# One of two final sums moved to TensorE and PSUM, and a two-step product on GpSimd replaced by one VectorE instruction

## The chip, the cores and the metric

The kernel runs on one core of a Trainium2 chip. The metric is the device time of one launch in microseconds (us). PE is TensorE, PEld its weight loads, DVE is VectorE, ACT is ScalarE, POOL is GpSimd and SP is SyncE, which only issues DMAs here.

## The reference

The input x is 32 sequences of 256 tokens with 128 features in f32. The program is an attention layer, a layer norm, and a mixture-of-experts layer with 8 experts of which each token uses the best two, and at the very end

```
x = _layernorm(x + _L0_ffn_ref(x, ...), axis=-1)      # no gain, no bias: (x - mean) / sqrt(var + 1e-5)
# inside _L0_ffn_ref:  out = res + sum over the two chosen experts of weight * expert(token)
```

So for each token the last stage adds three rows of 128 numbers (what the token carried, and the outputs of its two experts), takes mean and variance over the 128, and scales and shifts the row.

## The kernel before

The work is done in four stages, one behind the other. Attention runs over 32 sequences. A short stage then plans the blocks of tokens for each expert. The expert stage runs over 71 blocks of 256 tokens and scatters its results, already weighted, into `y_scratch` in device memory: one half of it holds the first expert's result of each token, the other half the second's. Only when the last of these scatters has landed may the final stage begin.

The final stage is the one that is changed. It runs over 16 pairs of sequences (`NB // 2`), 512 tokens each, which is a tile of 128 partitions by `RT` = 4 rows of 128. Each engine has its own program for it, with the pair as its loop, and semaphores tie them together. Each engine works strictly in the order of its program. For pair c:

- SP (L449 to L458) loads both halves, `yv[:, p, 0]` and `yv[:, p, 1]`, 256 KB each, into one of four slots, three pairs ahead, and stores the finished tile `o_sb` of the pair before.
- DVE (L1628 to L1645) adds `yv[.., 0]` and `x12` (what the tokens carried; it stays in SBUF) into `acc1` at L1634, adds `yv[.., 1]` to that into `acc` at L1638, takes statistics of each of the four rows (`bn_stats`, L1642), waits for them, and combines them to mean and variance, `mv3` (`bn_aggr`, L1645). Then it goes on with the next pair. It never waits for POOL's results of recent pairs, only for slots used four pairs ago.
- POOL (L635 to L648) waits for `mv3` and makes four small results, each waiting for the one before: `ve3` = variance + 1e-5 (L642), `r3` = its power of -1/2 (L644), `mr3` = mean times `r3` (L646), and `nb3` = -`mr3` (L648).
- ACT (L1168 to L1175) waits for `nb3` and writes `o_sb` = `acc` * `r3` + `nb3`, one instruction for each of the four rows (L1174).

PE has no work in this stage. Its last work is the down projection of the last expert block (L998), which DVE reads out of PSUM at L1616. Its eight PSUM banks are free from then on. The counting semaphore `fin_dve` advances by `FIN` for each pair; `fin_pool` by 4; `fin_act` by 4. `c.n(per, k)` is the semaphore's value "per times c, plus k", `c.shift(-1)` is the pair before c, and `in_fours(engine, count, step, before, after)` runs `step` for each pair, the middle ones in a hardware loop of four, and for `after` more steps at the end.

Of the kernel before, what the change touches and what calls it, by code (L numbers as in the profile page):

```python
# [10 lines left out]
ALU = mybir.AluOpType  # L11
# [3 lines left out]
P = 128  # L15
EPS = 1e-5
# [39 lines left out]
def wait(eng, sem, value):  # L56

    if not isinstance(value, int) or value > 0:
        eng.wait_ge(sem, value)


def wait_apart(eng, sem, value, apart):

    if not isinstance(value, int) or value > 0:
        eng.wait_ge(sem, value)
        eng.sem_inc(apart)


def in_fours(eng, count, step, before=1, after=1, first=1):

    for i in range(-before, 4 * first):
        step(Item(0, i, count))
    last = (count - 1) // 4
    if first < last:
        with eng.Fori(first, last) as j:
            for off in range(4):
                step(Item(j, off, count))
    for i in range(4 * last, count + after):
        step(Item(0, i, count))


def build(nc, x, wq, wk_down, wv_down, wk_up, wv_up, wo, g1, be1, mix_w, mix_b, g2, be2, router_w, w1, b1, w2, b2, out):
    NB, T, D = x.shape
# [12 lines left out]
    BLOCKS = 2 * TOKENS // BLOCK + EXPERTS - 1  # L96
# [7 lines left out]
    with ExitStack() as ctx:  # L104
# [4 lines left out]
        def sb(name, shape, dt=F32, part=None):  # L109
            return (part or stay).enter_context(nc.sbuf_tensor(name, shape, dt))  # L110

        def sem(name):
# [4 lines left out]
        bank = [X[:, i] for i in range(4)] + R  # L117


        ident = sb("ident", [P, P])  # L120
# [130 lines left out]
        dest = sb("dest", [P, 4, 2], U32)  # L251
        yb = sb("yb", [P, 4, 2, D])
        yv = sb("yv", [P, 4, 2, RT, D])
        acc1 = sb("acc1", [P, RT, D])
        acc = sb("acc", [P, 4, RT, D])
        st3 = sb("st3", [P, 2, RT, 6])
        mv3 = sb("mv3", [P, 4, RT, 2])
        ve3 = sb("ve3", [P, RT])
        r3 = sb("r3", [P, 4, RT])
        mr3 = sb("mr3", [P, RT])  # L260
        nb3 = sb("nb3", [P, 4, RT])
        o_sb = sb("o_sb", [P, 4, RT, D])

# [5 lines left out]
                 "plan_dve fold_pe fold_act fold_dve apart_pool apart_pe apart_dve apart_sp "  # L269
                 "xb_in0 xb_in1 xb_in2 xb_in3 t_done zt_done zt_lo_done w1_hi_moved up_done silu_done "  # L270
                 "down_done y_read y_scaled dest_done y_sent0 y_sent1 y_sent2 y_sent3 "
                 "yv_in0 yv_in1 yv_in2 yv_in3 fin_dve fin_pool fin_act o_out0 o_out1 o_out2 o_out3").split()
        S = {n: sem(n) for n in names}
        xq_in = [S["xq_in0"], S["xq_in1"]]
        xr_in = [S["xr_in0"], S["xr_in1"]]
# [20 lines left out]
        silu_done, down_done, y_read, dest_done = (S[n] for n in "silu_done down_done y_read dest_done".split())  # L296
        y_scaled, zt_lo_done, w1_hi_moved = S["y_scaled"], S["zt_lo_done"], S["w1_hi_moved"]
        fold_pe, fold_act, fold_dve = S["fold_pe"], S["fold_act"], S["fold_dve"]
        fin_dve, fin_pool, fin_act = (S[n] for n in "fin_dve fin_pool fin_act".split())

        A_DVE, A_POOL, B_DVE, B_POOL = 5, 6, 6, 5

        R_DVE = 27
        FIN = 2 + 2 * RT
        QUEUED = 16 * 2 * RT
        PLAN = 15
        SET_DVE = 17
# [63 lines left out]
        def _(sp):  # L371
# [77 lines left out]
            def step(i):  # L449
                c, p = i.shift(3), i.shift(3).slot  # L450
                if c.exists():
                    wait(sp, fin_dve, c.n(FIN, 2 - 4 * FIN))
                    for k in range(2):
                        sp.dma_start(yv[:, p, k], y_t[c.n(1)][:, k]).then_inc(yv_in[p], 16)
                c, p = i.shift(-1), i.shift(-1).slot
                if c.exists():
                    wait(sp, fin_act, c.n(RT, RT))
                    sp.dma_start(pair_t[c.n(1)], o_sb[:, p]).then_inc(o_out[p], 16)  # L458
# [7 lines left out]
        def _(pool):  # L466
# [39 lines left out]
            def wait(eng, sem, value):  # L506
                wait_apart(eng, sem, value, S["apart_pool"])
# [127 lines left out]
            def step(i):  # L635
                c, p = i, i.slot
                if c.exists():
                    wait(pool, fin_dve, c.n(FIN, FIN))

                    wait(pool, fin_act, c.n(RT, -3 * RT))  # L640
                    wait(pool, fin_pool, c.n(4))
                    pool.tensor_scalar(ve3[:], mv3[:, p, :, 1], EPS, None, ALU.add, ALU.bypass).then_inc(fin_pool, 1)  # L642
                    wait(pool, fin_pool, c.n(4, 1))
                    pool.tensor_tensor(r3[:, p], ve3[:], half_neg[:, 0:RT], ALU.pow).then_inc(fin_pool, 1)  # L644
                    wait(pool, fin_pool, c.n(4, 2))
                    pool.tensor_tensor(mr3[:], mv3[:, p, :, 0], r3[:, p], ALU.mult).then_inc(fin_pool, 1)  # L646
                    wait(pool, fin_pool, c.n(4, 3))
                    pool.tensor_scalar(nb3[:, p], mr3[:], -1.0, None, ALU.mult, ALU.bypass).then_inc(fin_pool, 1)  # L648

            in_fours(pool, NB // 2, step, before=0, after=0)  # L650

# [2 lines left out]
        def _(pe):  # L654
# [357 lines left out]

            in_fours(pe, BLOCKS, step, before=2, after=1)


        @block.scalar
        def _(act):
# [150 lines left out]
            def step(i):  # L1168
                c, p = i, i.slot
                if c.exists():  # L1170
                    wait(act, fin_pool, c.n(4, 4))
                    wait(act, o_out[p], c.uses(ring=4) - 16)
                    for t in range(RT):
                        nc.scalar.activation(o_sb[:, p, t], acc[:, p, t], ACT.Identity, bias=nb3[:, p, t:t + 1],  # L1174
                                             scale=r3[:, p, t:t + 1]).then_inc(fin_act, 1)  # L1175
# [5 lines left out]
        def _(dve):  # L1181
# [191 lines left out]
            def step(b):  # L1373
                even = b.parity == 0
                maxes(b, 1)
                subtract(b, 1)
                second_stats(b.shift(-4))
                latents(b.shift(-2))
                if even:
                    route(b.pair_shift(-3), 2, 17)  # L1380
                else:
                    route(b.pair_shift(-3), 20, R_DVE)

                maxes(b.shift(1), 0)
                subtract(b.shift(1), 0)
                reciprocals(b.shift(-1))
                second_norm(b.shift(-3), b)
                first_norm(b.shift(-2), b)
                router(b.shift(-4), b)
                first_stats(b.shift(-2))  # L1390
                if even:
                    route(b.shift(1).pair_shift(-3), 17, 20)
                else:
                    route(b.shift(1).pair_shift(-3), 0, 2)
# [230 lines left out]
            in_fours(dve, BLOCKS, step, before=2, after=1)  # L1625


            def step(i):  # L1628
                c, p = i, i.slot
                if not c.exists():  # L1630
                    return
                wait(dve, yv_in[p], c.uses(32, ring=4))
                wait(dve, fin_dve, c.n(FIN, 2 - FIN))
                v.tensor_tensor(acc1[:], yv[:, p, 0], x12[:, bass.ds(c.n(RT), RT), :], ALU.add).then_inc(fin_dve, 1)  # L1634

                wait(dve, fin_act, c.n(RT, -3 * RT))
                wait(dve, fin_dve, c.n(FIN, 1))
                v.tensor_tensor(acc[:, p], acc1[:], yv[:, p, 1], ALU.add).then_inc(fin_dve, 1)  # L1638
                wait(dve, fin_dve, c.n(FIN, 2))
                wait(dve, fin_pool, c.n(4, -12))  # L1640
                for t in range(RT):
                    v.bn_stats(st3[:, i.parity, t], acc[:, p, t]).then_inc(fin_dve, 1)  # L1642
                wait_apart(dve, fin_dve, c.n(FIN, 2 + RT), S["apart_dve"])
                for t in range(RT):
                    v.bn_aggr(mv3[:, p, t], st3[:, i.parity, t]).then_inc(fin_dve, 1)  # L1645

            in_fours(dve, NB // 2, step, before=0, after=0)


# [22 lines left out]
```

## Time and profile before

| | |
|---|---|
| median of 3 runs | 817.37 us (817.17 to 818.77) |
| profiled execution, its own time | 820.94 us |
| its span in the profile | 818.9 us |
| PE busy | 693.3 us, 85% |
| DVE busy | 618.4 us, 76% |
| ACT busy | 520.1 us, 64% |
| POOL busy | 480.6 us, 59% |
| final stage, first DVE instruction to end of span | 764.9 to 818.9 us |

The shares are averages over all four stages. PE has the highest share, but in the final stage it has none. For a change in the final stage only the rows of the final stage count: what each engine does there in the course of one pair, and which of them has no idle time.

### The profile page before, as it was taken

Reading aid. Unit: us, or ns where it says so; the run is one execution under the profiler, and the core shown is the slowest. Engines: PE = TensorE matmul, PEld = TensorE weight load, DVE = VectorE, ACT = ScalarE, POOL = GpSimd, SP = SyncE. Lnnn points to the kernel's source line nnn. Section 1 sums busy time; section 2 is a strip of 40 time slices with the busy share of each in tenths; the row PEclk is TensorE's granted clock in tenths of the full one; section 3 lists DMA queues with packets and bytes.
Section 4 is the critical chain, followed back from the end, with each engine's and each line's share of the span. In section 5 each row is a group of like instructions: output and inputs, shape, how many; then the busy total and the mean of one; then the engine's idle time right before and its main releaser. Section 6 shows DMA issues by size and latency. Waiting matters only on the chain.

```text
span 818.9 us, 28673 instructions
## 1 busy us (share of the span) xinstructions
PE 693.3 (85%) x8227; PEld 615.5 (75%) x8228; DVE 618.4 (76%) x2179; ACT 520.1 (64%) x1289; POOL 480.6 (59%) x695
## 2 busy tenths in 40 slices
PE   5789999999999999999998742999999999998000
PEld 4577888888888788787886631999999999998000
DVE  2446788999998999999988865677777777776585
ACT  1457777777777777777775131766666666664155
POOL 2001535777777777777777664355555555556475
PEclk9889999999999999999999555999999999999555
DMA  5012324322122222212122113222222222221585
GB/s 136 14 35 59 113 63 116 110 77 76 48 73 62 62 59 64 72 51 73 50 62 66 55 40 106 68 76 78 70 77 77 72 73 72 68 81 44 175 265 176
DMA packets 78074, 65.84 MB, mean 80 GB/s; under 512 B 20019, under 2 KB 64542, under 8 KB 78008
## 3 DMA queue, kind: packets, MB, share of 16 engines
q1 hardware_dynamic: 69368, 47.95, 21.4%
q0 software_dynamic: 8640, 17.06, 6.4%
q8 instruction: 34, 0.56, 0.3%
q14 instruction: 32, 0.26, 0.1%
HBM read 41.04 MB, written 24.84 MB: 80 GB/s over the span
## 4 chain that ended last, share of the span: by engine, by line
PE 44%; POOL 28%; issue 18%; DVE 4%; POOLq 2%; ACT 2%; DMA 1%; SPq 0%; DVEq 0%; ACTq 0%
PE bank L998 15%; POOL queue_scratch L530 7%; PE scores L987 4%; PE scores L986 4%; PE scores L988 4%; POOL rs L540 3%; PE bank L727 3%; POOL r L548 2%; POOL r L644 2%; POOL x L569 2%; POOL x L576 2%; PE bank L974 2%; POOL x1c L579 2%; PE scores L702 2%; PE bank L742 1%
## 5 line engine op out<-in xcount | busy, mean ns | idle before, releaser
L628 POOL DMA_INDIRECT y_scratch<-yb,dest x142 | 138.0, 972 | 118.9 <-DVE gate_b L1600 93.9
L1155 ACT ACTIVATE hT<-scores,b_cur 128x256 f32<-128x256 f32 x284 | 111.2, 474 | 74.6 <-PE scores L988 73.6
L1034 ACT ACTIVATE probsT<-bank 128x512 f32<-128x512 f32 x192 | 113.3, 608 | 49.3 <-PE bank L727 49.3
L998 PE MATMUL bank<-w_sb,hT 128*128 x1136 | 138.3, 275 | 0.0
L998 PEld LDWEIGHTS bank<-w_sb,hT 128*128 128x128 f32 x1136 | 132.3, 192 | 0.0
L727 PE MATMUL bank<-ident,diff 128*128 128x128 f32 x768 | 118.3, 284 | 1.0 <-ACT ys L1060 1.0
L1221 DVE TENSOR_REDUCE negm<-scores 128x4 f32<-128x1024 f32 x64 | 78.2, 1222 | 34.9 <-PE scores L712 34.8
L727 PEld LDWEIGHTS bank<-ident,diff 128*128 128x128 f32 x768 | 84.7, 142 | 20.3 <-issue 12.5
L1044 ACT ACTIVATE diff<-scores,negm 128x256 f32<-128x256 f32 (+1 forms) x256 | 86.9, 432 | 6.5 <-DVE negm L1222 6.4
L986 PE MATMUL scores<-zT_hi,w_cur 128*128 128x256 f32 x284 | 86.3, 304 | 0.0
L987 PE MATMUL scores<-zT_lo,w_cur 128*128 128x256 f32 x284 | 80.5, 283 | 0.0
L988 PE MATMUL scores<-zT_hi,w_cur 128*128 128x256 f32 x284 | 80.1, 282 | 0.0
L530 POOL DMA_INDIRECT queue_scratch<-rows_all,slots x64 | 65.5, 1023 | 21.3 <-issue 20.0
L530 POOL DMA_INDIRECT queue_scratch<-stage,slots x64 | 65.7, 1026 | 20.6 <-issue 20.6
L565 POOL TENSOR_TENSOR cen<-a_sb,mv 128x256 f32<-128x256 f32 x29 | 18.0, 621 | 101.2 <-DVE mv L1267 95.5
L1606 DVE CAST w_cur<-w_sb 128x512 fp32r x71 | 32.2, 453 | 50.6 <-issue 30.2
L742 PE MATMUL bank<-probsT,v_sb 128*32 128x256 f32 (+1 forms) x1024 | 66.6, 332 | 1.5 <-DVE logits L1256 1.2
L746 PE MATMUL bank<-probsT,ones_col 128*32 128x256 f32 (+1 forms) x1024 | 65.0, 326 | 0.0
L702 PE MATMUL scores<-k_sb,q_sb 32*128 32x256 f32 x512 | 46.4, 430 | 14.3 <-ACT diff L1044 12.3
L1060 ACT COPY ys<-bank 128x512 f32<-128x512 f32 x64 | 38.6, 603 | 29.1 <-PE bank L746 28.2
L987 PEld LDWEIGHTS scores<-zT_lo,w_cur 128*128 128x128 f32 x284 | 54.7, 192 | 0.0
L986 PEld LDWEIGHTS scores<-zT_hi,w_cur 128*128 128x128 f32 x284 | 54.4, 192 | 0.2 <-ACT w_cur L1164 0.2
(226 smaller groups left out, 1700.5 us busy)
## 6 DMA issues: line engine op xcount, KB each, us to landing
xb<-queue_scratch SPq DMA_DIRECT2D x71, 132.0 KB, 2.1
rec_bc<-recips_scratch SPq DMA_DIRECT2D x128, 64.0 KB
yv<-y_scratch SPq DMA_DIRECT2D x32, 256.0 KB, 3.1
xq<-in_L_attn_x SPq DMA_DIRECT2D x32, 128.0 KB, 2.4
xr<-in_L_attn_x SPq DMA_DIRECT2D x32, 128.0 KB, 2.4
w_sb<-in_L_ffn_w SPq DMA_DIRECT2D x16, 256.0 KB, 3.2
out<-o_sb SPq DMA_DIRECT2D x16, 256.0 KB, 2.5
y_scratch<-yb,dest POOLq DMA_INDIRECT x142
```

Source lines behind the costliest of these rows:

```text
L530: pool.indirect_dma_start(out=queue_d, out_offset=bass.IndirectOffsetOnAxis(ap=slots[:, q.parity, k, t:t + 1], axis=0), in_=row, in_offset ...
L628: pool.indirect_dma_start(out=y_d, out_offset=bass.IndirectOffsetOnAxis(ap=dest[:, p, m:m + 1], axis=0), in_=yb[:, p, m, :], in_offset=Non ...
L727: ins = tr(o[:, r * P:(r + 1) * P], diff[:, g, r, at:at + P], ident[:])
L742: mm(o[LAT * r:LAT * (r + 1), at:T], v_sb[:, p, n, g, :], pt, start=first, stop=not first, skip_group_check=True)
L986: mm(o, hi, zT_hi[:, p], start=True, stop=False)
L987: mm(o, hi, zT_lo[:, p], start=False, stop=False)
L988: ins = mm(o, lo, zT_hi[:, p], start=False, stop=True)
L998: ins = mm(bank[4 + p][:, m * P:(m + 1) * P], hT[:, p, f, m * P:(m + 1) * P], w2_sb[:, bass.ds(e, 1), f, :].rearrange("p e d -> p (e d)"), ...
L1034: nc.scalar.activation(probsT[:, g, f].rearrange("p r k -> p (r k)"), ring(f"f{f}", g, c)[:], ACT.Exp).then_inc(exp_done, 1)
L1044: ins = nc.scalar.activation(diff[:, g, r, at:at + n], X[:, r, at:at + n], ACT.Identity, bias=negm[:, g, t, r:r + 1])
L1155: nc.scalar.activation(hT[:, p, f, :], bank[2 * p + f // 2][:, (f % 2) * BLOCK:(f % 2 + 1) * BLOCK], ACT.Silu, bias=b1_cur[:, p, f:f + 1]) ...
L1221: v.tensor_reduce(negm[:, g, 1], X[:, :, 0:T], axis=AX.X, op=ALU.max, negate=True)
```

## The change

The first sum moves from DVE to PE. A matrix product with the identity copies its operand, and two products that accumulate in the same PSUM bank add their operands: first `x12`, then `yv[.., 0]`, each 128 rows by 512 columns in f32. Four banks are used in turn (`bank[p]`, p is the pair's slot). DVE now makes one sum per pair, of the bank and `yv[.., 1]`, and waits for PE before it. `acc1` and `mr3` are gone.

POOL now makes `ve3` and `r3` only. DVE makes `nb3` = (mean * -1) * `r3` in one instruction, in a new helper `shift_of`. It stands in DVE's program for pair c-1 behind the sum of pair c and ahead of the statistics of pair c, and it waits for POOL's `r3` of pair c-1. ACT waits for `nb3` from DVE instead of POOL. SP frees a slot of `yv` when the sum that is now the only one is done (`1 - 4 * FIN` in place of `2 - 4 * FIN`). DVE's `bn_aggr` gets one more wait, for a `nb3` of three pairs ago.

```diff
-        FIN = 2 + 2 * RT
+        FIN = 1 + 2 * RT
@@ sync
-                    wait(sp, fin_dve, c.n(FIN, 2 - 4 * FIN))
+                    wait(sp, fin_dve, c.n(FIN, 1 - 4 * FIN))
@@ gpsimd
                     wait(pool, fin_dve, c.n(FIN, FIN))
+                    pool.tensor_scalar(ve3[:], mv3[:, p, :, 1], EPS, None, ALU.add, ALU.bypass).then_inc(fin_pool, 1)
+                    wait(pool, fin_pool, c.n(2, 1))
                     wait(pool, fin_act, c.n(RT, -3 * RT))
-                    wait(pool, fin_pool, c.n(4))
-                    pool.tensor_scalar(ve3[:], mv3[:, p, :, 1], EPS, None, ALU.add, ALU.bypass).then_inc(fin_pool, 1)
-                    wait(pool, fin_pool, c.n(4, 1))
                     pool.tensor_tensor(r3[:, p], ve3[:], half_neg[:, 0:RT], ALU.pow).then_inc(fin_pool, 1)
-                    wait(pool, fin_pool, c.n(4, 2))
-                    pool.tensor_tensor(mr3[:], mv3[:, p, :, 0], r3[:, p], ALU.mult).then_inc(fin_pool, 1)
-                    wait(pool, fin_pool, c.n(4, 3))
-                    pool.tensor_scalar(nb3[:, p], mr3[:], -1.0, None, ALU.mult, ALU.bypass).then_inc(fin_pool, 1)
@@ tensor
+            wait(pe, y_read, BLOCKS)
+
+            def step(i):
+                c, p = i, i.slot
+                if c.exists():
+                    o = bank[p]
+                    if c.shift(-4).exists():
+                        wait(pe, fin_dve, c.n(FIN, 1 - 4 * FIN))
+                    mm(o, ident[:], x12[:, bass.ds(c.n(RT), RT), :].rearrange("p t d -> p (t d)"), start=True, stop=False)
+                    wait(pe, yv_in[p], c.uses(32, ring=4))
+                    mm(o, ident[:], yv[:, p, 0].rearrange("p t d -> p (t d)"), start=False, stop=True).then_inc(fin_pe, 1)
+
+            in_fours(pe, NB // 2, step, before=0, after=0)
@@ scalar
-                    wait(act, fin_pool, c.n(4, 4))
+                    wait(act, fin_shift, c.n(1, 1))
@@ vector
+            def shift_of(c):
+                if c.exists():
+                    p = c.slot
+                    wait(dve, fin_pool, c.n(2, 2))
+                    v.scalar_tensor_tensor(nb3[:, p], mv3[:, p, :, 0], -1.0, r3[:, p], ALU.mult, ALU.mult
+                                           ).then_inc(fin_shift, 1)
+
             def step(i):
                 c, p = i, i.slot
                 if not c.exists():
+                    shift_of(c.shift(-1))
                     return
                 wait(dve, yv_in[p], c.uses(32, ring=4))
-                wait(dve, fin_dve, c.n(FIN, 2 - FIN))
-                v.tensor_tensor(acc1[:], yv[:, p, 0], x12[:, bass.ds(c.n(RT), RT), :], ALU.add).then_inc(fin_dve, 1)
-
+                wait(dve, fin_pe, c.n(1, 1))
                 wait(dve, fin_act, c.n(RT, -3 * RT))
+                v.tensor_tensor(acc[:, p], bank[p].rearrange("p (t d) -> p t d", t=RT), yv[:, p, 1], ALU.add
+                                ).then_inc(fin_dve, 1)
+                shift_of(c.shift(-1))
                 wait(dve, fin_dve, c.n(FIN, 1))
-                v.tensor_tensor(acc[:, p], acc1[:], yv[:, p, 1], ALU.add).then_inc(fin_dve, 1)
-                wait(dve, fin_dve, c.n(FIN, 2))
-                wait(dve, fin_pool, c.n(4, -12))
                 for t in range(RT):
                     v.bn_stats(st3[:, i.parity, t], acc[:, p, t]).then_inc(fin_dve, 1)
-                wait_apart(dve, fin_dve, c.n(FIN, 2 + RT), S["apart_dve"])
+                wait_apart(dve, fin_dve, c.n(FIN, 1 + RT), S["apart_dve"])
+                wait_apart(dve, fin_shift, c.n(1, -3), S["apart_dve"])
                 for t in range(RT):
                     v.bn_aggr(mv3[:, p, t], st3[:, i.parity, t]).then_inc(fin_dve, 1)
 
-            in_fours(dve, NB // 2, step, before=0, after=0)
+            in_fours(dve, NB // 2, step, before=0, after=1)
```

## Rows read from the trace of the kernel before

**Rows 1.** The page's slices (20.5 us each): PE's busy tenths, granted TensorE clock.
```profile
PE   5789999999999999999998742999999999998000
PEclk9889999999999999999999555999999999999555
```
**Rows 2.** Timeline, one pair of the final stage: start us, us, engine line op [idle before]
```profile
778.65 0.38 DVE L1645 BATCH_NORM_AGGREGATE mv<-st 128x2 f32<-128x6 f32 x4 [0.16 <-DVE st L1642]
...
779.69 0.69 DVE L1638 TENSOR_TENSOR acc<-acc,yv 128x512 f32<-128x512 f32 x1
779.91 0.57 POOL L648 TENSOR_SCALAR nb<-mr 128x4 f32<-128x4 f32 x1 [0.20 <-POOL mr L646]
...
780.51 1.65 ACT L1174 ACTIVATE o_sb<-acc,nb,r 128x128 f32<-128x128 f32 x4 [1.15 <-POOL nb L648]
780.66 0.23 POOL L642 TENSOR_SCALAR ve<-mv 128x4 f32<-128x4 f32 x1 [0.19 <-POOL nb L648]
781.07 1.04 POOL L644 TENSOR_TENSOR r<-ve,half_neg 128x4 f32<-128x4 f32 x1 [0.18 <-POOL ve L642]
781.45 0.38 DVE L1645 BATCH_NORM_AGGREGATE mv<-st 128x2 f32<-128x6 f32 x4 [0.16 <-DVE st L1642]
```
**Rows 3.** Timeline, the first pair and the start of the second.
```profile
764.93 0.69 DVE L1634 TENSOR_TENSOR acc<-yv,x 128x512 f32<-128x512 f32 x1 [9.61 <-DMA yv<-y_scratch]
765.66 0.69 DVE L1638 TENSOR_TENSOR acc<-acc,yv 128x512 f32<-128x512 f32 x1
766.38 0.87 DVE L1642 BATCH_NORM_STATS2 st<-acc 128x6 f32<-128x128 f32 x4
767.41 0.38 DVE L1645 BATCH_NORM_AGGREGATE mv<-st 128x2 f32<-128x6 f32 x4 [0.16 <-DVE st L1642]
767.71 0.66 DVE L1634 TENSOR_TENSOR acc<-yv,x 128x512 f32<-128x512 f32 x1
767.99 0.48 POOL L642 TENSOR_SCALAR ve<-mv 128x4 f32<-128x4 f32 x1 [7.62 <-DVE mv L1645]
```
**Rows 4.** Timeline, the end of the last pair.
```profile
810.51 0.38 DVE L1645 BATCH_NORM_AGGREGATE mv<-st 128x2 f32<-128x6 f32 x4 [0.16 <-DVE st L1642]
...
812.17 0.23 POOL L642 TENSOR_SCALAR ve<-mv 128x4 f32<-128x4 f32 x1 [0.19 <-POOL nb L648]
...
814.46 1.65 ACT L1174 ACTIVATE o_sb<-acc,nb,r 128x128 f32<-128x128 f32 x4 [0.80 <-POOL nb L648]
```
**Rows 5.** Timeline, planning stage: root on POOL, its product on DVE, ScalarE behind.
```profile
480.01 0.72 POOL L596 TENSOR_TENSOR r<-ve,half_neg 128x2 f32<-128x2 f32 x1 [0.90 <-DVE ve L1429]
480.76 0.16 DVE L1435 SCALAR_TENSOR_TENSOR nb<-mv,r 128x2 f32<-128x2 f32 x1 [1.04 <-POOL r L596]
480.84 0.36 DVE L1443 SCALAR_TENSOR_TENSOR logits<-bank,r,rb 128x8 f32<-128x8 f32 x2
...
480.96 0.88 ACT L1119 ACTIVATE rows_all<-x,nb,r 128x128 f32<-128x128 f32 x2 [1.36 <-DVE nb L1435]
```
**Rows 6.** Timeline, f32 matmuls at half clock (two records for one product).
```profile
466.87 1.91 PE L905 MATMUL scores<-wvo,ylT 128*128 128x128 f32 x8
...
468.58 0.57 PE L869 MATMUL bank<-ident,x 128*128 128x128 f32 x2
```
**Rows 7.** Windows: us, PE, PEld, DVE, ACT, POOL busy, PEclk, DMA share, GB/s.
```profile
760.00:765.00 5.00, 0.00 (x0) 0.00 (x0) 0.07 (x1) 0.00 (x0) 0.37 (x1) 0.50 0.42 129
```
**Rows 8.** The same columns, early attention and the expert stage's first microseconds.
```profile
39.00:42.30 3.30, 1.94 (x22) 1.59 (x26) 0.51 (x2) 2.76 (x8) 0.00 (x0) 1.00 0.13 38
42.30:45.70 3.40, 3.40 (x37) 2.95 (x30) 2.46 (x4) 0.60 (x1) 0.00 (x0) 0.50 0.01 2
45.70:49.10 3.40, 3.40 (x45) 2.37 (x43) 0.39 (x2) 2.94 (x8) 0.00 (x0) 1.00 0.00 0
```
**Rows 9.** Groups by line and form, DVE sums of 128x256: PSUM operand, then SBUF only.
```profile
L1616 DVE TENSOR_TENSOR yb<-bank,b_bc 128x256 f32<-128x256 f32 x71 | 30.2, 425 | 15.1 <-issue 11.2 <-PE bank L998 2.1
...
L1412 DVE TENSOR_TENSOR x<-x 128x256 f32<-128x256 f32 x4 | 1.7, 422 | 0.1
```

More of the change, by code:

```diff
@@ L253, in build @@
         yv = sb("yv", [P, 4, 2, RT, D])
-        acc1 = sb("acc1", [P, RT, D])
         acc = sb("acc", [P, 4, RT, D])
@@ L259, in build @@
         r3 = sb("r3", [P, 4, RT])
-        mr3 = sb("mr3", [P, RT])
         nb3 = sb("nb3", [P, 4, RT])
@@ L271, in build @@
                  "down_done y_read y_scaled dest_done y_sent0 y_sent1 y_sent2 y_sent3 "
-                 "yv_in0 yv_in1 yv_in2 yv_in3 fin_dve fin_pool fin_act o_out0 o_out1 o_out2 o_out3").split()
+                 "yv_in0 yv_in1 yv_in2 yv_in3 fin_pe fin_dve fin_shift fin_pool fin_act o_out0 o_out1 o_out2 o_out3").split()
         S = {n: sem(n) for n in names}
@@ L298, in build @@
         fold_pe, fold_act, fold_dve = S["fold_pe"], S["fold_act"], S["fold_dve"]
-        fin_dve, fin_pool, fin_act = (S[n] for n in "fin_dve fin_pool fin_act".split())
+        fin_pe, fin_dve, fin_shift, fin_pool, fin_act = (
+            S[n] for n in "fin_pe fin_dve fin_shift fin_pool fin_act".split())
         A_DVE, A_POOL, B_DVE, B_POOL = 5, 6, 6, 5
         R_DVE = 27
-        FIN = 2 + 2 * RT
+        FIN = 1 + 2 * RT
         QUEUED = 16 * 2 * RT
```

## The prediction

> **What bounds the kernel now.** I read the page's slices first. PE is busy nearly all the time until shortly before the last two slices and not at all in them, and its granted clock there is half, 1.2 GHz [rows 1]. The final stage is therefore no matter of PE, and the time of the whole is the time until the last scatter has landed, which the change doesn't touch, plus the final stage. So the second view is the timeline of that stage. It starts with DVE's first sum at 764.93 us, released by the landing of `yv` [rows 3], and ends with the span at 818.9, 54 us later.
>
> In the timeline of one pair the reader should look for the engine with no idle time. DVE's `bn_aggr` come every 2.80 us, at 778.65 and 781.45 [rows 2]; DVE is idle only for the 0.16 us in which it waits for its own statistics. POOL is no better off: `ve` starts 0.19 us behind the `nb` of the pair before, which is only the release. Its four small instructions with their three waits fill the same 2.8 us [rows 2]. Both are full. ACT has 1.15 us to spare and PE all of it. From the first pair to the last DVE needs (810.51 - 767.41) / 15 = 2.87 us per pair, the 0.07 over the typical 2.80 being a few hiccups [rows 3, 4].
>
> What matters for the change is the shape of the dependence. Today it runs one way: DVE makes `mv3`, POOL makes the root from it, ACT scales. DVE never waits for POOL's recent results. A full POOL costs nothing but a lag at the end: the last `bn_aggr` ends at 810.51 + 0.38 = 810.89, but POOL takes it up at 812.17, and ACT starts at 814.46, 3.57 us behind DVE [rows 4]. ACT's 1.65 and the last store follow: 816.11 to 818.9 is 2.80. From the end of DVE's last `bn_aggr` to the end of the span it is 8.02 us.
>
> **The change part by part.**
>
> *The sum that leaves DVE.* It takes away one instruction of 0.69 with its gap, 0.73 us per pair (764.93 to 765.66) [rows 3]. Taken alone DVE would need 2.80 - 0.73 = 2.07, plus what is added below.
>
> *The sum that stays* reads PSUM in place of a second SBUF operand. For 128x256 a sum with a PSUM operand takes 425 ns and one from SBUF alone 422 [rows 9], so I take 0.69 for 128x512 and 0.72 until the next instruction starts, as now (765.66 to 766.38) [rows 3]. The Trainium skill, in "VectorE: DVE Perf Modes", the section on the TRN2 errata, speaks against this part: its table charges an instruction from PSUM 120 fixed cycles where one from SBUF has 58. By an estimate from that page it would be 62 cycles, 65 ns, more per pair. The trace has 3 ns, and it decides.
>
> *The two products that leave POOL* take 2.80 - 0.41 (`ve` to `r`, 780.66 to 781.07) - 1.04 - 0.19 = 1.16 us off each of POOL's pairs [rows 2]. POOL then needs 0.41 + 1.04 + 0.19 = 1.64 per pair and waits for DVE in each. At the end the lag of 3.57 falls to: release 0.20 (767.79 to 767.99) [rows 3], `ve` to `r` 0.41, `r` 1.04 [rows 2], release of DVE 0.03, the product 0.16, release of ACT 0.04, as in the planning stage, where the same three steps stand behind each other (480.01 + 0.72 to 480.76, 480.92 to 480.96) [rows 5]. That is 1.88, so the end gains 3.57 - 1.88 = 1.69 us.
>
> *The new wait on DVE.* This is the part that decides. `shift_of` of pair c-1 stands in DVE's program behind the sum of pair c and ahead of its statistics, and waits for POOL's root of pair c-1. That root can only start when DVE's `bn_aggr` of pair c-1 is done. Behind the waiting instruction are queued the four `bn_stats` and four `bn_aggr` of pair c, and on these waits POOL's next root. So a ring is closed, with nothing but the sum of 0.7 us inside the time of waiting. From the end of one pair's last `bn_aggr` to the next one's: release of POOL 0.20, `ve` to `r` 0.41, `r` 1.04, release of DVE 0.03, from the product to the first `bn_stats` 0.13 (between the 0.08 of 480.76 to 480.84 and its whole 0.16) [rows 2, 3, 5], `bn_stats` to `bn_aggr` 1.03 (766.38 to 767.41), `bn_aggr` 0.38 [rows 3]. That is 3.22. The added second wait and semaphore instruction ahead of `bn_aggr` stand in no row. I bound them by 0 and by the whole gap of 0.16 that today's wait there leaves, and take 0.07. The ring is 3.29 us against 2.87, and DVE stands idle for over 0.8 us in each.
>
> *Whether POOL is held up in the ring.* In today's trace POOL's small instructions stretch when they meet DVE's two-operand sums: `ve` at 767.99 takes 0.48 instead of 0.23, ending 0.10 behind the sum that ends at 768.37, and `nb` at 779.91 ends at 780.48, 0.10 behind the sum from 779.69 to 780.38 [rows 2, 3]. In the changed kernel `ve` always falls under a sum. If that sum stretches it too, the ring grows by 0.25 to 3.54. If it doesn't, it stays 3.29. No row has a small POOL instruction under a sum with a PSUM operand, so both are kept. I take 3.29 because a sum that reads one operand from PSUM asks SBUF for one stream less. The Trainium skill says just that, in "SBUF — State Buffer", the section Who interferes with whom: two SBUF inputs of a DVE instruction shut out a GpSimd instruction that reads SBUF, one input doesn't. By that rule it is 3.29; by today's stretching carried over it is 3.54. The trace agrees with the first half of the rule (the 0.48), and has nothing on the second.
>
> *PE.* Its first product, of `x12`, can run as soon as the last block is out of PSUM and costs nothing. The second must wait for the first `yv`, and the clock is then at half [rows 7]. At that clock four products of 128 columns take 1.71 us from the first start to the next line's (466.87 to 468.58), 0.43 each, and one alone takes 0.57, so 0.14 beside its columns [rows 6]. For 512 columns it is 4 x 0.43 + 0.14 = 1.85, and with 0.05 for the release the first sum of DVE starts at 766.85. From there 0.72 + 1.03 + 0.38 + 0.07 give the first `mv3` at 769.05, against 767.79: 1.26 us later. This is not hidden, as nothing else could run. After that PE needs 2 x 1.71 = 3.42 per pair at half clock and 1.71 at full clock. At full clock the ring covers it. At half clock it is 0.13 longer than the ring and would set the pace. PE will be at work without a break when the ring starts. In early attention the stretch from 42.3 to 45.7, in which PE was busy throughout at half clock, is followed by full clock, and the one from 39.0 to 42.3, in which it was busy for 1.94 of 3.30 us, by half clock [rows 8]. So I expect it to rise and possibly to fall and rise again, with PE, which may run up to three pairs ahead, hidden after the second pair. That second pair comes at PE's pace: 3.42 + 0.12 for the product that now stands ahead of its statistics, 3.54, which is 0.25 over the ring.
>
> *SP's queue.* The slot of `yv` comes free with a sum that still comes within the pair, and the landing has three pairs' time. ACT's 1.65 fit into 3.3. Both cost nothing; if the loads were late, DVE's waits would show it.
>
> *The sum.* First pair +1.26. Fifteen rings 15 x 3.29 = 49.35, +0.25 for the second pair, +0.3 for hiccups (now 15 x 0.07 = 1.1, of which the new idle time hides most) = 49.90 against 15 x 2.873 = 43.10, so +6.80. End -1.69. Together +6.37 us. The profiled execution would go from 820.94 to 827.3, its span from 818.9 to 825.3. It lies 3.6 us over the median of the runs, so the forecast for the median is 817.37 + 6.4 = 823.8 us.
>
> **The rivals.** *PE sets the pace* at 1.2 GHz throughout. Then the last sum starts at 766.85 + 15 x 3.42 = 818.15, its `mv3` is there 2.33 later, at 820.5, and 8.02 - 1.69 = 6.33 behind it the span ends: 826.8, +7.9, 825.3 us. For it: the clock that is at half when it starts. [...]
>
> *POOL held up by the sum*: 15 x 0.25 = 3.75 more, 827.5 us. For it: the two stretched instructions. Against: PSUM operand.
>
> *DVE's wait for the root is short*, the other side. The place is that one wait, its price 15 times what the ring is over 2.87, and it decides at a ring of (43.1 + 1.69 - 1.26) / 15 = 2.90 us: 0.39 less than my sum. If the root were there when the sum of the next pair is done, DVE would need 2.07 + 0.13 + 0.07 = 2.27 per pair, and the kernel would win 15 x 0.60 + 1.69 - 1.26 = 9.4 us: 808.0. For that the 1.68 us from `mv3` to the root's release would have to fit in the 0.64 that the sum leaves. The records of POOL's root say 1.04 by itself, so only records that overstate it would do. At a ring between 2.80 and 3.00 there would be no measurable change.
>
> *The change doesn't do what it says*: DVE's wait could be for an older root. But `c.shift(-1).n(2, 2)` is the second count of the pair just before, whose `ve` waits for all eight counts of its statistics.
>
> **How the numbers follow.** Ring at 3.29: 0.58, 823.8 us. PE's pace: 0.15, 825.3. POOL held up: 0.14, 827.5. A short wait or none: 0.09 in all, 0.05 of it faster and 0.04 within what can be measured. The rest of 0.04 is a stage that meets something slower still. The ring without the extra wait and with the product at 0.08 is 3.17, 1.8 us less: 822.0. Its hiccups may be less and the first release shorter, so the low end is 821.0; the high end is 828.0, past the held-up POOL. Measurements of this kernel can tell about 0.2%, 1.6 us, from no change. Slower by over that: 0.91. Within: 0.04. Faster: 0.05.
>
> **What would show each step.** In the changed profile DVE should be idle for 0.8 to 1.0 us per pair, ended by POOL's root, ahead of the new product. `bn_aggr` should come every 3.3 us. `ve` should take 0.23 throughout (0.48 or so: POOL is held up). The sum from PSUM should take 0.69. If DVE's idle time ends with PE's product instead, PE sets the pace, and the clock's column should say 0.50. The lag from the last `bn_aggr` to ACT should be about 1.9. The prediction is wrong if the pairs come faster than 3 us.

## The result, and the profile after

In the first comparison the changed kernel takes 830.54 us (828.28 to 830.62, 4 runs) against 818.07 before (817.17 to 820.75, 4 runs). The ratio is 1.0138, 95% interval 1.0115 to 1.0160: slower, by 12.5 us on the medians. Two more comparisons of the same two kernels, below, gave 827.1 against 818.9 and 826.46 against 818.51: ratios 1.0091 (1.0060 to 1.0122) and 1.0097 (1.0081 to 1.0113), 8 us. The profiled execution of the changed kernel took 828.28 us, its span is 826.1.

The page's slices of the changed kernel, to be set beside [rows 1]:

```profile
PE   5789999999999999999996744999999999995851
...
PEclk9999999999999999999999555999999999998896
```

PE now has work in the last slices, and its clock there is mostly full. The stage is longer nevertheless. The timeline of one pair in the middle of the stage answers to [rows 2]:

```profile
784.30 0.38 DVE L1660 BATCH_NORM_AGGREGATE mv<-st 128x2 f32<-128x6 f32 x4 [0.33 <-DVE st L1656]
784.60 0.69 DVE L1651 TENSOR_TENSOR acc<-scores,yv 128x512 f32<-128x512 f32 x1
784.88 0.22 POOL L639 TENSOR_SCALAR ve<-mv 128x4 f32<-128x4 f32 x1 [1.91 <-DVE mv L1660]
785.10 0.41 SPq L457 DMA_DIRECT2D out<-o_sb  x1
785.45 1.03 POOL L642 TENSOR_TENSOR r<-ve,half_neg 128x4 f32<-128x4 f32 x1 [0.34 <-POOL ve L639]
...
786.50 0.16 DVE L1640 SCALAR_TENSOR_TENSOR nb<-mv,r 128x4 f32<-128x4 f32 x1 [1.22 <-POOL r L642]
786.60 0.87 DVE L1656 BATCH_NORM_STATS2 st<-acc 128x6 f32<-128x128 f32 x4
...
787.80 0.38 DVE L1660 BATCH_NORM_AGGREGATE mv<-st 128x2 f32<-128x6 f32 x4 [0.33 <-DVE st L1656]
```

The ring can be read off line by line: `bn_aggr` 0.38, release 0.20, `ve` to `r` 0.57, `r` 1.03, release 0.02, product to statistics 0.10, statistics to `bn_aggr` 1.20, together 3.50 us. DVE is idle for 1.22 us ahead of the product and the record says for whom: POOL's root. POOL in turn is idle for 1.91 us, for DVE's `mv`. Two engines that wait for each other in turn are both idle for a good part of each pair. The waits of the whole stage say the same:

```profile
POOL ve L639 <- DVE mv L1660: 37.2, 16, 9.2
...
DVE nb L1640 <- POOL r L642: 18.0, 16, 1.8
DVE acc L1651 <- PE scores L1019: 12.7, 2, 11.9
```

DVE waits for POOL in all 16 pairs and for PE in the first two alone. The first pairs answer to [rows 3]:

```profile
764.02 2.07 PE L1019 MATMUL scores<-yv,ident 128*128 128x512 f32 x2 [9.18 <-DMA yv<-y_scratch]
...
766.20 0.69 DVE L1651 TENSOR_TENSOR acc<-scores,yv 128x512 f32<-128x512 f32 x1 [11.92 <-PE scores L1019]
...
767.95 0.38 DVE L1660 BATCH_NORM_AGGREGATE mv<-st 128x2 f32<-128x6 f32 x4 [0.15 <-DVE st L1656]
...
770.53 1.02 PE L1017 MATMUL scores<-x,ident 128*128 128x512 f32 x2
...
774.27 0.38 DVE L1660 BATCH_NORM_AGGREGATE mv<-st 128x2 f32<-128x6 f32 x4 [0.15 <-DVE st L1656]
774.57 0.66 DVE L1651 TENSOR_TENSOR acc<-scores,yv 128x512 f32<-128x512 f32 x1
774.85 0.23 POOL L639 TENSOR_SCALAR ve<-mv 128x4 f32<-128x4 f32 x1 [1.71 <-DVE mv L1660]
...
775.26 1.04 POOL L642 TENSOR_TENSOR r<-ve,half_neg 128x4 f32<-128x4 f32 x1 [0.18 <-POOL ve L639]
```

Here, ahead of the hardware loop, the gap ahead of `bn_aggr` is 0.15 and not 0.33, and the one ahead of `r` 0.18 and not 0.34. The ring is 3.14 to 3.16 there. `wait` issues nothing where its count is not above zero, so the first four pairs skip the wait for an old `nb3` ahead of `bn_aggr` and the one for ScalarE between `ve` and `r`. The first product of `yv` takes 2.07 us at half clock. The last pair answers to [rows 4]:

```profile
819.31 0.38 DVE L1660 BATCH_NORM_AGGREGATE mv<-st 128x2 f32<-128x6 f32 x4 [0.27 <-DVE st L1656]
819.89 0.22 POOL L639 TENSOR_SCALAR ve<-mv 128x4 f32<-128x4 f32 x1 [1.82 <-DVE mv L1660]
820.39 1.03 POOL L642 TENSOR_TENSOR r<-ve,half_neg 128x4 f32<-128x4 f32 x1 [0.28 <-POOL ve L639]
821.45 0.16 DVE L1640 SCALAR_TENSOR_TENSOR nb<-mv,r 128x4 f32<-128x4 f32 x1 [1.76 <-POOL r L642]
821.65 1.65 ACT L1182 ACTIVATE o_sb<-acc,nb,r 128x128 f32<-128x128 f32 x4 [1.70 <-DVE nb L1640]
```

The last four pairs stand behind the loop, where the counts are constants: the two gaps are 0.27 and 0.28 here. From the end of the last `bn_aggr` to ACT it is now 821.65 - 819.69 = 1.96 us, against 3.57.

To compare kernels free of what happens in the stages ahead I take the length of the final stage from DVE's last reading of a down projection (L1616 before, started at 754.25; L1624 after, 753.23) to the end of the span. The table holds it for all profiles; the mean pair is from the first to the last `bn_aggr`, over 15.

| kernel | final stage, us | mean pair, us | median of runs, us | against before (95%) |
|---|---|---|---|---|
| before | 64.7 and 64.5 | 2.87 | 818.1 to 818.9 | |
| changed | 72.9, 73.0, 72.8 | 3.42 | 830.5, 827.1, 826.5 | 1.0138, 1.0091, 1.0097 |
| e1 two waits out of the ring | 69.5 | 3.21 | 823.62 | 1.0068 (1.0045 to 1.0091) |
| e2 PE's sum alone | 61.6 | 2.63 | 815.44 | 0.9963 (0.9947 to 0.9979) |
| e3 the product on DVE alone | 78.1 | 3.87 | 832.04 | 1.0153 (1.0127 to 1.0179) |
| e4 product behind the statistics | 60.6 | 2.62 | 815.5 | 0.9956 (0.9931 to 0.9982) |
| e5 PE kept at work | 71.7 | 3.42 | 826.54 | 1.0084 (1.0051 to 1.0117) |
| e6 two more waits | 75.4 | 3.59 | 830.64 | 1.0128 (1.0084 to 1.0172) |
| e8 e4 and e5 | 60.5 | 2.67 | 813.58 | 0.9940 (0.9928 to 0.9953) |
| e10 one load per pair | 56.6 | 2.41 | 812.1 | 0.9913 (0.9889 to 0.9937) |

### The profile page after: what moved, and what is told of

Same layout as the page of the kernel before. It is cut to its first block, busy times and chain, and to the rows that moved or that the text cites. A ratio compares the mean times of both kernels' runs of the same rounds, so it can differ in the third digit from the quotient of the medians.

```text
span 826.1 us, 28720 instructions
## 1 busy us (share of the span) xinstructions
PE 725.5 (88%) x8291; PEld 626.3 (76%) x8292; DVE 607.9 (74%) x2179; ACT 520.0 (63%) x1289; POOL 466.5 (56%) x663
## 4 chain that ended last, share of the span: by engine, by line
PE 49%; POOL 22%; issue 16%; DVE 7%; ACT 2%; POOLq 2%; DMA 1%; DVEq 0%; SPq 0%; ACTq 0%
PE bank L992 15%; POOL queue_scratch L529 6%; PE scores L980 4%; PE scores L981 4%; PE scores L982 4%; PE bank L721 4%; POOL rs L539 2%; PE scores L696 2%; PE bank L736 2%; PE bank L968 2%; POOL r L642 2%; PE bank L740 2%; POOL r L547 2%; POOL x L575 2%; POOL x L568 2%
## 5 line engine op out<-in xcount | busy, mean ns | idle before, releaser
L721 PEld LDWEIGHTS bank<-ident,diff 128*128 128x128 f32 x768 | 84.3, 142 | 20.4 <-issue 12.7
L1182 ACT ACTIVATE o_sb<-acc,nb,r 128x128 f32<-128x128 f32 x64 | 26.3, 482 | 46.5 <-DVE nb L1640 46.5
```

The source lines that it names most:

```text
L721: ins = tr(o[:, r * P:(r + 1) * P], diff[:, g, r, at:at + P], ident[:])
```

## The experiments

Theory A is the ring: DVE waits for POOL's root of the pair before, and POOL's next root for DVE's statistics behind that wait. Its rivals are that PE and its clock set the pace (C), and, for the part by which the ring came out longer than forecast, that fulfilled waits cost nothing (B).

**e1_waits_out: two fulfilled waits taken out of the ring.**

```diff
 @@ gpsimd
+                    wait(pool, fin_act, c.n(RT, -3 * RT))
                     wait(pool, fin_dve, c.n(FIN, FIN))
 ...
                     wait(pool, fin_pool, c.n(2, 1))
-                    wait(pool, fin_act, c.n(RT, -3 * RT))
 @@ vector
+                wait(dve, fin_shift, c.n(1, -3))
                 wait(dve, yv_in[p], c.uses(32, ring=4))
 ...
-                wait_apart(dve, fin_shift, c.n(1, -3), S["apart_dve"])
                 for t in range(RT):
                     v.bn_aggr(mv3[:, p, t], st3[:, i.parity, t]).then_inc(fin_dve, 1)
```

> The changed kernel with two waits taken out of the ring: POOL's wait for ScalarE stands ahead of ve (where it stood before the change) instead of between ve and r, and DVE's wait for an old nb3 stands ahead of the sum instead of ahead of bn_aggr. Theory A (the ring DVE, POOL, DVE sets the pace, and a wait that is long fulfilled still costs its 0.16 to 0.18 us in it, inside the hardware loop): the gap from ve to r falls from 0.34 to 0.18 and the one ahead of bn_aggr from 0.33 to 0.15, the ring in the loop from 3.50 to about 3.16, and the kernel wins 8 x 0.34 + 0.5 = 3.2 us on the changed one. Theory B (fulfilled waits cost nothing, the gaps are something else of the loop): no change, within 1 us. Theory C (PE's pace or clock is what costs): no change.

Timeline of the same stretch of e1:

```profile
785.82 0.38 DVE L1660 BATCH_NORM_AGGREGATE mv<-st 128x2 f32<-128x6 f32 x4 [0.15 <-DVE st L1657]
786.16 0.69 DVE L1652 TENSOR_TENSOR acc<-scores,yv 128x512 f32<-128x512 f32 x1
786.39 0.23 POOL L640 TENSOR_SCALAR ve<-mv 128x4 f32<-128x4 f32 x1 [1.73 <-DVE mv L1660]
...
786.80 1.04 POOL L642 TENSOR_TENSOR r<-ve,half_neg 128x4 f32<-128x4 f32 x1 [0.18 <-POOL ve L640]
```

Both gaps are back at 0.15 and 0.18 inside the loop, and the ring is 3.17 (782.65 to 785.82). The stage is 3.4 us shorter, against 3.2 expected. The median is 3.5 below the changed kernel's 827.1 in the same comparison, but the runs overlap (822.1 to 827.2 against 825.4 to 830.0), so it is the traces that carry this reading. So B falls: a wait that was fulfilled long ago, with the semaphore instruction that goes with it, costs 0.16 to 0.18 us where its place is in a ring, with its value from a register as in this loop.

**e2_pe_sum: the first half of the change alone.** PE's program and DVE's one sum are as in the changed kernel, POOL's four steps and ACT's wait as in the kernel before, and DVE has neither the product nor the waits for it. Against the changed kernel, shortened:

```diff
 ...
-                    wait(pool, fin_act, c.n(RT, -3 * RT))
                     pool.tensor_tensor(r3[:, p], ve3[:], half_neg[:, 0:RT], ALU.pow).then_inc(fin_pool, 1)
+                    wait(pool, fin_pool, c.n(4, 2))
+                    pool.tensor_tensor(mr3[:], mv3[:, p, :, 0], r3[:, p], ALU.mult).then_inc(fin_pool, 1)
+                    wait(pool, fin_pool, c.n(4, 3))
+                    pool.tensor_scalar(nb3[:, p], mr3[:], -1.0, None, ALU.mult, ALU.bypass).then_inc(fin_pool, 1)
 @@ vector
-                shift_of(c.shift(-1))
 ...
```

> Only the first half of the change: the sum is on PE and in PSUM, POOL makes its four small results as before, and DVE waits for none of them. Theory A: no ring, and POOL sets the pace with its own chain. Its four steps are 0.41 + 1.22 + 0.40 + 0.43 = 2.46 us a pair where nothing holds them up, so the pairs come every 2.5 us against 2.87 before; the first pair is 1.3 us later, and the kernel is 4 us faster than before (about 813). Theory C (the sum on PE is what costs, by its clock or its loads): slower than before by 6 us or more, DVE waiting for PE in each pair.

```profile
785.51 0.23 POOL L641 TENSOR_SCALAR ve<-mv 128x4 f32<-128x4 f32 x1 [0.21 <-POOL nb L647]
...
785.92 1.04 POOL L643 TENSOR_TENSOR r<-ve,half_neg 128x4 f32<-128x4 f32 x1 [0.18 <-POOL ve L641]
...
787.13 0.20 POOL L645 TENSOR_TENSOR mr<-mv,r 128x4 f32<-128x4 f32 x1 [0.18 <-POOL r L643]
...
787.53 0.24 POOL L647 TENSOR_SCALAR nb<-mr 128x4 f32<-128x4 f32 x1 [0.20 <-POOL mr L645]
```

POOL's four steps take 2.47 us (783.04 to 785.51 from one `ve` to the next) against 2.80, and none is stretched: `nb` is 0.24 where it was 0.57 [rows 2]. The kernel is 3.5 us faster than before, the stage 3.1 us shorter. The loss is not in PE's part. That part is a gain, a little below the 4 us expected: POOL does not set the pace throughout. The pairs come every 2.63 us in the mean but between 2.0 and 4.0, DVE waits for PE in nine of them (16.0 us, 11.8 of it at the first) and PE for the landing of `yv`.

**e3_shift: the second half alone**, on the kernel before: both sums stay on DVE, `shift_of` stands behind them. Shortened, with POOL's and ACT's part as in the changed kernel, both moved or added waits included:

```diff
                 v.tensor_tensor(acc[:, p], acc1[:], yv[:, p, 1], ALU.add).then_inc(fin_dve, 1)
+                shift_of(c.shift(-1))
                 wait(dve, fin_dve, c.n(FIN, 2))
 ...
```

> Only the second half of the change, on the kernel before: both sums stay on DVE, POOL makes ve and r, DVE the product nb3 in the same place, behind the sums of the next pair. Theory A: the ring is there without PE: 0.20 + 0.48 (ve held up by a sum) + 0.34 + 1.04 + 0.12 + 0.87 + 0.33 + 0.38 = 3.8 us in the loop, some 3.4 outside it, against 2.87: 15 x 0.73 = 11 later, 1.7 won at the end, so 9 us slower than before (about 826). Theory C: without PE's part nothing is lost, and the end wins 1.7 us: 816.

```profile
784.47 0.38 DVE L1648 BATCH_NORM_AGGREGATE mv<-st 128x2 f32<-128x6 f32 x4 [0.33 <-DVE st L1644]
784.78 0.69 DVE L1636 TENSOR_TENSOR acc<-yv,x 128x512 f32<-128x512 f32 x1
785.04 0.51 POOL L639 TENSOR_SCALAR ve<-mv 128x4 f32<-128x4 f32 x1 [1.91 <-DVE mv L1648]
...
785.50 0.69 DVE L1640 TENSOR_TENSOR acc<-acc,yv 128x512 f32<-128x512 f32 x1
785.89 1.19 POOL L642 TENSOR_TENSOR r<-ve,half_neg 128x4 f32<-128x4 f32 x1 [0.34 <-POOL ve L639]
...
787.12 0.16 DVE L1626 SCALAR_TENSOR_TENSOR nb<-mv,r 128x4 f32<-128x4 f32 x1 [0.92 <-POOL r L642]
```

The stage is 13.4 us longer than before and the kernel 13.1 us slower, more than the 9 expected: the second sum stretches `r` too, to 1.19 here. The ring is 3.87 us in the mean where 3.6 was expected, and 0.2 of the difference is this `r`. That settles what the prediction left open, whether DVE's sums hold POOL up. The small instructions first in e3, where the sums have two SBUF operands, then in the changed kernel, where one comes from PSUM, duration in ns as least, median, most:

```profile
L639 POOL TENSOR_SCALAR ve<-mv x16: 224/474/727, 765.8 to 823.8; 128x4 f32<-128x4 f32 x16
L642 POOL TENSOR_TENSOR r<-ve,half_neg x16: 1027/1250/1351, 766.4 to 824.3; 128x4 f32<-128x4 f32 x16
```

```profile
L639 POOL TENSOR_SCALAR ve<-mv x16: 224/227/241, 768.5 to 819.9; 128x4 f32<-128x4 f32 x16
L642 POOL TENSOR_TENSOR r<-ve,half_neg x16: 1026/1032/1041, 769.0 to 820.4; 128x4 f32<-128x4 f32 x16
```

In the changed kernel `ve` starts under the sum in nearly every pair, but `r` mostly behind it (at 785.45, the sum ends at 785.29). In e4_late, below, `r` starts under such a sum too, and takes 1.04 all the same:

```profile
782.78 0.69 DVE L1653 TENSOR_TENSOR acc<-scores,yv 128x512 f32<-128x512 f32 x1 [0.26 <-PE scores L1020]
...
783.24 1.04 POOL L643 TENSOR_TENSOR r<-ve,half_neg 128x4 f32<-128x4 f32 x1 [0.18 <-POOL ve L641]
```

A sum with an operand from PSUM doesn't hold POOL up. By the rule of the Trainium skill ("SBUF — State Buffer", Who interferes with whom) it should be so, and now both halves of it have a number here: 474 and 227 ns.

**e0_again and e9_after_again: the changed kernel twice more.** No edit.

> The changed kernel once more, for a second profile. Theory A: the same ring, 3.50 us in the loop and 3.15 outside it, and a final stage of 72 to 73 us from DVE's last reading of a down projection to the end. If the half clock of PE takes part, the stage is longer in a profile with more of it, and DVE then waits for PE.

> The changed kernel a third time, with more rounds, for the size of the loss. Theory A: the final stage takes 72.9 us again, 8.2 us more than the kernel before, so the median is 8 us over that of before (827), and what goes beyond it in the first comparison (12.5 us) is scatter of the stages ahead, whose end lies between 752 and 755.5 in the profiles taken so far. If instead the median comes out 12 us over before again, a part of the loss isn't in the final stage.

The stage took 73.0 and 72.8 us, and the medians are 8.2 and 8.0 us over before. So 8 us of the loss lie in the final stage (72.9 against 64.7), and that is what repeats. What the first comparison has beyond it is not in the stage. One thing ahead of it does differ between profiles of the same kernel. These are windows at the start of the expert stage, of the changed kernel's first profile and of e0_again (the columns are those of [rows 7]):

```profile
512.20:514.80 2.60, 2.60 (x24) 2.60 (x24) 1.52 (x9) 2.60 (x9) 0.00 (x0) 0.98 0.02 6
```

```profile
512.20:514.80 2.60, 2.60 (x14) 2.60 (x14) 1.21 (x6) 2.52 (x8) 0.00 (x0) 0.50 0.19 52
```

In one the clock has risen, in the other not yet, and PE gets through 24 records or 14. In e0_again the last reading of a down projection comes at 755.08 instead of 753.23. All of these 1.85 us are there at the first such reading (517.54 against 515.69), and 1.1 of them were there ahead of this window (ACT's first `zT_hi` at 508.68 against 507.57), so its clock accounts for 0.75 at most. That such differences made the first comparison's runs long is not shown, as the three long ones have no trace. Their mean granted clock is on record, 0.945 to 0.947 against 0.951 for the profiled one, and e0_again's longest run, 830.04 us, has 0.945 as well. But another run of e0_again took 825.4 at 0.948.

**e4_late: the product behind the statistics**, with e1's two waits out of the way and one wait added on POOL that keeps `ve3` from being overwritten. The place alone, shortened:

```diff
 ...
-                shift_of(c.shift(-1))
 ...
                 for t in range(RT):
                     v.bn_aggr(mv3[:, p, t], st3[:, i.parity, t]).then_inc(fin_dve, 1)
+                shift_of(c.shift(-1))
```

> Both halves of the change, with the product nb3 of pair c-1 moved behind the bn_aggr of pair c, so that the root has a whole pair's time, and the two waits out of the way as in e1. Theory A: the ring is open. DVE needs 2.07 + 0.15 = 2.2 us a pair, POOL 1.7, so neither sets the pace; what is next is the loads of yv, three transfers of 256 KB a pair at the 300 GB/s or so of the fullest slices, 2.5 to 2.6 us. With 1.5 us lost at the first pair and 1.2 won at the end the final stage takes 60 to 61 us against 64.7: about 814, 9 us under the e1 kernel. Theory C (PE's pace or clock is what costs): still slower than before.

```profile
DVE acc L1653 <- PE scores L1020: 16.2, 9, 11.7
```

```profile
775.00:800.00 25.00, 18.25 (x37) 6.41 (x38) 18.89 (x95) 15.48 (x39) 11.68 (x19) 1.00 0.97 302
```

DVE waits for a root only once more, 1.7 us behind the last pair. The stage is 60.6 us, 8.9 below e1, which differs from it only by this place and the added wait, and at 815.5 us the kernel is faster than before (814 was expected). DVE now waits for PE in nine pairs, PE for the landing of `yv`, and the window says why: the DMA engines are busy for 0.97 of it.

**e5_warm: PE kept at work** until shortly before the first `yv` lands.

```diff
             wait(pe, y_read, BLOCKS)
+            for _ in range(10):
+                mm(bank[7][:], ident[:], x12[:, 0:RT, :].rearrange("p t d -> p (t d)"), start=True, stop=True)
```

> The changed kernel with ten products of the identity and x12 into an unused bank ahead of PE's loop, so that PE is at work until shortly before the first yv lands. Theory A: the clock is at 2.4 GHz when the first product of yv runs, it takes 1.0 instead of 2.07 us, the first sum starts 1.0 us earlier and everything behind it too; the ring stays 3.50 in the loop. Wins 1.0 us on the changed kernel (826). Theory C (the clock sets the pace of the stage): wins 3 us or more.

```profile
766.10 1.12 PE L1021 MATMUL scores<-yv,ident 128*128 128x512 f32 x2 [0.45 <-DMA yv<-y_scratch]
...
767.33 0.69 DVE L1653 TENSOR_TENSOR acc<-scores,yv 128x512 f32<-128x512 f32 x1 [10.82 <-PE scores L1021]
```

The product takes 1.12 instead of 2.07 us, and the stage is 1.2 us shorter, against 1.0 expected. The ring is unchanged at 3.50. The trace also has a stretch in which the clock fell back in mid-stage:

```profile
791.70:795.00 3.30, 3.30 (x5) 1.30 (x4) 1.74 (x10) 1.28 (x4) 1.25 (x2) 0.51 0.70 227
```

The pairs around it (start of the last `bn_aggr` records) are 3.38 and 3.51 us apart (792.77, 796.15, 799.66), as in the changed kernel's own profile (791.66, 795.04, 798.55). PE's pace and its clock cost the first pair and nothing else; C falls. The median of 826.54 doesn't by itself tell the 1.2 us from the scatter; the trace does.

**e6_more_waits: two more fulfilled waits on a constant** in the ring.

```diff
                     wait(pool, fin_pool, c.n(2, 1))
+                    wait(pool, y_scaled, 2 * BLOCKS)
+                    wait(pool, y_scaled, 2 * BLOCKS)
                     wait(pool, fin_act, c.n(RT, -3 * RT))
```

> The changed kernel with two more waits on POOL between ve and r, for a count of an earlier stage that has long been reached, each with its semaphore instruction as the others there have. Theory A (each fulfilled wait in the ring costs): 0.10 us each, the difference of 0.18 and 0.28 in the gap behind ve for one wait more on a constant; the ring grows by 0.2, the kernel loses 15 x 0.2 = 3 us on the changed one (830). Theory B (such waits cost nothing): no change.

```profile
788.53 1.03 POOL L644 TENSOR_TENSOR r<-ve,half_neg 128x4 f32<-128x4 f32 x1 [0.53 <-POOL ve L639]
```

The gap ahead of `r` grows from 0.34 to 0.53, the ring from 3.50 to 3.69 (787.20 to 790.89), the stage by 2.5 us, against 3 expected. That is about 0.1 us per wait on a constant, in nearly every one of the 15 rings. The median of 830.64 stands against a kernel before of 818.86; its ratio of 1.0128 (1.0084 to 1.0172) overlaps with the changed kernel's, so here too the trace carries the reading.

**e7_before_again: the kernel before once more.**

> The kernel before once more, for a second profile and for the scatter of the time. Expected: ratio 1.00 within 0.003. The final stage, from DVE's last reading of a down projection, takes 64.7 us again, and what differs between the profiles lies ahead of it, in stretches in which the clock is granted at half.

The ratio is 0.9991 (0.9970 to 1.0012), the stage 64.5 us.

**e8_late_warm: e4 and e5 together.**

> e4_late with the ten products of e5_warm ahead of PE's loop. Theory A: the first sum comes 1.0 us earlier, as in e5; behind it the loads set the pace as in e4, and since they start at the same time, part of the 1.0 us is waited away again. 0.3 to 1.0 us faster than e4_late, final stage 59.6 to 60.3 us, 814.5 to 815.2. If the loads aren't the bound, the whole 1.0 us stays.

The stage stays at 60.5 us, outside the 59.6 to 60.3 expected. The first sum does come earlier after the last reading (12.0 us instead of 12.7), but the loads start no sooner, and the time is waited away behind them. The median is 813.58, 0.9940 of before (0.9928 to 0.9953): the fastest kernel of the study that leaves nothing out, though what sets it apart from e4 lies within the scatter of the stages ahead.

**e10_one_load: e4 with one load of `yv` for each pair.** It leaves the first expert's result out. Of its edit against e4 only SP's part is shown; PE and DVE take the second half for both and wait for half the count.

```diff
-                    for k in range(2):
+                    for k in range(1, 2):
                         sp.dma_start(yv[:, p, k], y_t[c.n(1)][:, k]).then_inc(yv_in[p], 16)
 ...
```

> e4_late with one load of yv per pair instead of two: PE's second product takes the same half as DVE's sum, so the first expert's result is left out of the output and the second one's counted twice. Theory A (in e4_late the transfers set the pace, 2.6 us a pair for 768 KB): with 512 KB a pair DVE's own 2.2 us is the bound, the pairs come every 2.1 to 2.4 us, and the final stage falls from 60.6 to 55 or 56 us. If something else holds e4_late (PE, the hardware loop), it stays within 1.5 us of 60.6.

```profile
775.00:800.00 25.00, 20.12 (x41) 6.77 (x40) 21.17 (x107) 17.29 (x43) 13.12 (x23) 1.00 0.79 223
```

The stage falls to 56.6 us, a little above the 55 or 56 expected. The pairs come every 2.1 to 2.4 us but for the second (3.4), one of 3.1 and the last (2.6), and the DMA engines are at 0.79. So with the ring open it is the transfers that hold e4.

## Why the prediction was wrong

It forecast 823.8 us with 821.0 to 828.0, and the measured 830.54 lies outside. The direction was right, and the ring that it named is there, but a loss of 6.4 us was forecast where 12.5 was measured. Of the 6.8 us between forecast and measurement 1.8 lie in the final stage, in the terms below; 0.7 is the kernel before, whose median was 817.37 when the forecast was made and 818.07 in the comparison; the other 4.3 lie outside the stage and stay open. Point by point:

- *What bounds the kernel* held. The second profile of the kernel before has the same stage (64.5 us), and e2 shows both engines gaining when the sum leaves DVE.
- *The new wait on DVE* is the step that failed, in its size: two fulfilled waits in the ring were priced at 0.07 us together and cost 0.34. The mechanism is shown by e3 (there without PE), e2 (gone with the product) and e4 (gone when the product stands later). The ring was priced at 3.29 us and is 3.50 in the hardware loop. The terms `r`, releases, `bn_aggr` and the product came out within 0.03. Two did not: statistics to `bn_aggr` was 1.10 with an allowance of 0.07 for the added wait, and is 1.20, beyond even the 0.16 that the prediction took for its upper bound (the gap grew by 0.18; the wait is for the `nb3` of four pairs ago, not three); `ve` to `r` was 0.41, as today, and is 0.57. For the second the diff was misread: `wait(pool, fin_act, ...)` isn't new, but it was moved from ahead of `ve` to between `ve` and `r`, into the ring, and the prediction doesn't mention it.
- *The ring over the stage.* The 15 intervals took 51.36 us instead of 49.90. In e1, with the two waits out of the ring, they took 48.18, so the waits cost 3.2 us where 15 x 0.07 = 1.05 was allowed. They did not cost 15 x 0.34, as only eight of the intervals are the loop's (28.07 us); the first three, 9.48, skip both waits, and the four behind the loop, 13.81, have them on constants. The other way went the second pair: priced at PE's pace, 3.54 us, it came 3.18 behind the first, with the clock risen in the course of it.
- *The first pair* was priced at 1.26 later and came 1.56 later (15.10 us from the last reading to the end of the first `bn_aggr`, against 13.54). The product of 512 columns takes 2.07 us at half clock, not 1.85, which is most of it: the 0.14 beside the columns, from a product of 128, was too little for one of 512.
- *The end* gained 1.61 us against 1.69.
- The sum of the three is +8.21 us for the stage, against +6.37 forecast.
- *From the profile to the median.* The prediction put the changed median at 817.37 + 6.4, that is, it took the stages ahead as fixed. Their end lies anywhere from 751.2 to 755.5 us in the profiles of this study, of all kernels, and medians of four to six runs of the changed kernel came out at 830.5, 827.1 and 826.5. With 8.2 in place of 6.4 the forecast would have been 825.6, which is 1.5 and 0.9 us from the later two and 4.9 from the first. Why the first comparison shows 4.3 us more than the stage gives stays open.
- *The rivals.* POOL held up by the sum: no, `ve` is 227 ns. That the sum asks SBUF for one stream less was a good reason, and e3 shows it. PE sets the pace: no, e5 and the waits. DVE's wait is short: no, 1.22 us.
- *The granted clock* was expected to rise and possibly fall again. It rose during the second pair and stayed full for most of the stage, while PE was busy for little more than half of it (in the changed kernel 13.89 of the 25 us from 775 to 800 at a granted 1.00):

```profile
775.00:800.00 25.00, 13.89 (x28) 4.74 (x28) 14.18 (x71) 11.55 (x29) 9.19 (x16) 1.00 0.74 228
```

In the kernel before, a stretch in which PE was busy throughout, ahead of the expert stage, shows the lower level:

```profile
485.50:492.50 7.00, 7.00 (x34) 6.91 (x34) 6.08 (x19) 1.38 (x3) 5.48 (x6) 0.50 0.31 97
```

## What to carry to other kernels

Before taking work off a busy engine, look which way the results flow: two engines that are both full but linked one way run side by side, and one short instruction that must wait for the other's fresh result links them in a ring, whose length is the sum of all steps that now stand one behind the other. Where such an instruction is wanted, put it where the result has long been there (here, behind the next pair's statistics: 8.9 us). In a ring count each wait instruction, also fulfilled ones, and look in a diff for waits that only moved.

## What was not expected of the hardware

- A wait that is long fulfilled, with the semaphore instruction beside it, costs about 0.10 us against a constant (e6, gap 0.34 to 0.53 for two; the last pair of the changed kernel, 0.28 against 0.18) and 0.16 to 0.18 against a register's value (e1, 0.34 to 0.18 on POOL and 0.33 to 0.15 on DVE).
- A two-operand SBUF sum on DVE stretches POOL's power instruction too, if that starts under the sum: 1.25 us in the median against 1.03 (e3 and the changed kernel). In the kernel before, where it starts ahead of the sum (781.07, the next sum at 781.75), it keeps its 1.04.
- A sum of 128x512 with a PSUM operand takes 687 ns in the median of 16, one from SBUF alone 692, so PSUM costs nothing here, as the 128x256 rows had said [rows 9].
